# Graph network with expert layers: the second graph weight applied before or after the sum over the edges

## What was changed

The middle stage no longer multiplies by `lw`: it splits the normalised rows themselves and stores them. The last stage sums them over the edges into `agg`, transposes the sums of each node tile, multiplies them by `lw` and adds the product to the node's row. The sum of a window of 64 nodes is put together by ScalarE (first half, a copy) and VectorE (second half, an addition). The experts start two slots later, and the ring of one-hot matrices has three slots and not four. The table blocks under `apart` get a base table of their own and a version with the product, `sum_products`.

```diff
-HOTS = 4
+HOTS = 3
...
-                    elif what == "turn4":
-                        pe.wait_ge(s_xn4, tile(g, 2 * j + w))
-                        for k in range(w):
-                            for f in range(F):
-                                last = nc.tensor.transpose(bank[3][:, k * D + f * P:k * D + (f + 1) * P],
-                                                           behind(j)[:, k, f * P:(f + 1) * P], ident[:, :])
-                    else:
-                        for k in range(w):
-                            for f in range(F):
-                                last = nc.tensor.matmul(bank[3][:, k * D:(k + 1) * D], x4[:, f, k * P:(k + 1) * P],
-                                                        lws[:, f, :], start=(f == 0), stop=(f == F - 1))
...
+                def upper_rows(g):
+                    for k in range(width(g)):
+                        act.wait_ge(s_xn4, tile(g, k) + 1)
+                        nc.scalar.activation(behind(k // 2)[:, k % 2, :].bitcast(F32R), before(k), ACT.Copy).then_inc(s_upper, 1)
...
+                def lower_rows(g):
+                    for k in range(width(g)):
+                        dve.wait_ge(s_upper, tile(g, k) + 1)
+                        last = nc.vector.tensor_tensor(before(k).bitcast(F32R), before(k), behind(k // 2)[:, k % 2, :],
+                                                       ALU.subtract)
+                    last.then_inc(s_lower, 1)
...
-            AT_SUM, AT_NORM, AT_TURN, AT_LOG, AT_PICK, AT_MASK, AT_FFN = 1, 2, 3, 4, 5, 6, 7
+            AT_AGG, AT_PROD, AT_SUM, AT_NORM, AT_TURN, AT_LOG, AT_PICK, AT_MASK, AT_FFN = range(1, 10)
...
+                    if s % 2 == 1 and s < EGROUPS:
+                        m = (s - 1) // 2
+                        t, (a, b) = halves(m)[0]
+                        act.wait_ge(s_prod, s)
+                        if t >= 2:
+                            act.wait_ge(s_aturn, t - 1)
+                        nc.scalar.activation(agg[a:b, t % 2, :], window_bank(m)[a:b, :], ACT.Copy).then_inc(s_half, 1)
+                    t = tile_at(s, AT_AGG + 1)
+                    if t is not None:
+                        act.wait_ge(s_aturn, t + 1)
+                        if t:
+                            act.wait_ge(s_aprod, t)
+                        nc.scalar.activation(aggt[:, :, :], turned_sums().rearrange("p (f n) -> p f n", f=F),
+                                             ACT.Copy).then_inc(s_aturned, 1)
...
-                        pe.wait_ge(s_sum, m - 1)
+                        pe.wait_ge(s_half, m - 1)
+                    if opens and m >= 3:
+                        pe.wait_ge(s_sum, m - 2)
...
+                    t = tile_at(s, AT_PROD)
+                    if t is not None:
+                        if t == 0:
+                            pe.wait_ge(s_lw, 16)
+                        else:
+                            pe.wait_ge(s_row, t)
+                        pe.wait_ge(s_aturned, t + 1)
+                        if t:
+                            pe.wait_ge(s_xt, 2 * t)
+                        for f in range(F):
+                            last = nc.tensor.matmul(sum_product(), aggt[:, f, :], lws[:, f, :],
+                                                    start=(f == 0), stop=(f == F - 1))
+                        last.then_inc(s_aprod, 1)
...
+                    t = tile_at(s, AT_AGG)
+                    if t is not None:
+                        pe.wait_ge(s_sum, 2 * t + 2)
+                        if t >= 2:
+                            pe.wait_ge(s_oht, t - 1)
+                        for f in range(F):
+                            last = nc.tensor.transpose(turned_sums()[:, f * P:(f + 1) * P],
+                                                       agg[:, t % 2, f * P:(f + 1) * P], ident[:, :])
+                        last.then_inc(s_aturn, 1)
...
+                    m = (s - 1) // 2
+                    if s % 2 == 1 and 1 <= m < WINDOWS:
+                        t, (a, b) = halves(m)[1]
+                        dve.wait_ge(s_prod, min(s, EGROUPS))
+                        dve.wait_ge(s_half, m)
+                        nc.vector.tensor_tensor(agg[a:b, t % 2, :], window_bank(m)[a:b, :], agg[a:b, t % 2, :],
+                                                ALU.add).then_inc(s_sum, 1)
...
-                        for q, a, b in window_parts(m):
-                            dve.wait_ge(s_accin, group_of(q) * 16 + 16)
-                            last = nc.vector.tensor_tensor(row(q)[a:b, :], window_bank(m)[a:b, :], row(q)[a:b, :], ALU.add)
-                        last.then_inc(s_sum, 1)
...
+                        dve.wait_ge(s_aprod, t + 1)
+                        dve.wait_ge(s_accin, group_of(t) * 16 + 16)
+                        nc.vector.tensor_tensor(row(t), sum_product(), row(t), ALU.add).then_inc(s_row, 1)
```

More of the change, by code:

```diff
@@ L33 @@
 U = 4
-TABLES = (U, U)
+TABLES = (U, U + 1)
 EDGE_TILES = 784
@@ L940, in edge_block @@
                 h = h_tab[layer]
-                tabs = acc_tab[layer]
+                tabs = acc_tab[layer][-U:]
+                filled = TABLES[layer] - U
                 def later(i):
@@ L955, in _ @@
                         sp.wait_ge(s_zero, 1)
-                        sp.dma_start(tabs[0][ROWS:TABLE_ROWS, :], zeros[:, 0:D]).then_inc(s_clear, 16)
-                        for u in range(1, U):
+                        if not filled:
+                            sp.dma_start(tabs[0][ROWS:TABLE_ROWS, :], zeros[:, 0:D]).then_inc(s_clear, 16)
+                        for u in range(0 if filled else 1, U):
                             flat = tabs[u].rearrange("(p r) d -> p (r d)", p=P)
@@ L1088, in tables_load @@
         def tables_load(sp, g, s, layer, acc_free):
-            n = TABLES[layer]
+            n = U
+            tabs = acc_tab[layer][-U:]
             acc_free()
-            sp.dma_start(acc[:, :, :], node_rows(acc_tab[layer][0], g)).then_inc(s.load, 16)
+            sp.dma_start(acc[:, :, :], node_rows(tabs[0], g)).then_inc(s.load, 16)
             for u in range(1, n):
@@ L1095, in tables_load, with tables_add @@
                 wait_apart(sp, s.used, g * (n - 1) + u - 1)
[L1096 to L1099 removed]
+                sp.dma_start(part[:, :, :], node_rows(tabs[u], g)).then_inc(s.load, 16)
+        def tables_add(dve, g, s):
+            n = U
             for u in range(1, n):
@@ L1105, in tables_add, with sum_tables @@
             dve.wait_ge(s.used, g * (n - 1) + n - 1)
-        def sum_tables(layer):
-            tb = Tables(f"t{layer}")
-            s_back = sem(f"t{layer}_back")
+        def sum_tables():
+            tb = Tables("t0")
+            s_back = sem("t0_back")
             with nc.Block() as block:
@@ L1126, in _, with sum_products, acc_free @@
                         with dve.Fori(0, GROUPS) as g:
-                            tables_add(dve, g, tb, layer)
+                            tables_add(dve, g, tb)
+            fresh()
+        def sum_products():
+            tb = Tables("t1")
+            s_back = sem("t1_back")
+            s_lw = sem("t1_lw")
+            s_base = sem("t1_base")
+            s_turn = sem("t1_turn")
+            s_turned = sem("t1_turned")
+            s_prod = sem("t1_prod")
+            s_done = sem("t1_done")
+            with ExitStack() as c5, nc.Block() as block:
+                lws = c5.enter_context(nc.sbuf_tensor("t1_lws", [P, F, D], F32))
+                turned = c5.enter_context(nc.sbuf_tensor("t1_turned_rows", [P, GT, D], F32))
+                @block.sync
+                def _(sp):
+                    with sp.If(sp.value_load(apart[:, :], min_val=0, max_val=1) == 1):
+                        sp.dma_start(lws[:, :, :], lw.rearrange("(f p) d -> p f d", p=P)).then_inc(s_lw, 16)
+                        with sp.Fori(0, GROUPS) as g:
+                            def acc_free():
+                                wait_apart(sp, s_back, g * 16)
+                            tables_load(sp, g, tb, 1, acc_free)
+                            wait_apart(sp, tb.used, g * (U - 1) + U - 1)
+                            sp.dma_start(part[:, :, :], node_rows(acc_tab[1][0], g)).then_inc(s_base, 16)
+                            wait_apart(sp, s_done, g * GT + GT)
+                            sp.dma_start(node_rows(acc_tab[1][0], g), acc[:, :, :]).then_inc(s_back, 16)
+                        sp.wait_ge(s_back, 16 * GROUPS)
+                @block.vector
+                def _(dve):
+                    with dve.If(dve.value_load(apart[:, :], min_val=0, max_val=1) == 1):
+                        with dve.Fori(0, GROUPS) as g:
+                            tables_add(dve, g, tb)
+                            dve.wait_ge(s_base, g * 16 + 16)
+                            for k in range(GT):
+                                dve.wait_ge(s_prod, g * GT + k + 1)
+                                nc.vector.tensor_tensor(acc[:, k, :], bank[2 + k % 2][:, 0:D], part[:, k, :],
```

(68 more changed lines are left out.)

38 lines of the change are left out of this document (10 added, 28 removed).

## What the kernel has to compute

```python
def _L1_gnn_ref(x, edge_src, edge_dst, edge_val, weight, bias):
    h = x @ weight
    msgs = edge_val[:, None] * h[edge_src]
    agg = jax.ops.segment_sum(msgs, edge_dst, num_segments=N_NODES)
    return agg + bias
...
x = x + _L0_gnn_ref(_layernorm(x, axis=-1), src, dst, edge_weight, ...)
x = x + _L0_ffn_ref(_layernorm(x, axis=-1)[None], ...)[0]     # 8 experts, all of them, gated
x = x + _L1_gnn_ref(_layernorm(x, axis=-1), src, dst, edge_weight, ...)
x = x + _L1_ffn_ref(_layernorm(x, axis=-1)[None], ...)[0]     # 32 experts, the best one
```

## The kernel as it stood

| what | us |
| --- | --- |
| median of 3 runs (lowest, highest) | 2987.5 (2977.49, 2990.97) |
| the profiled execution, its own time | 2990.56 |
| its span | 2988.5 |
| TensorE busy (matmul) in the span | 2609.3, 87% |
| VectorE, ScalarE, GpSimd busy | 2165.1, 1523.3, 1945.0 |
| middle stage, 1400 to 1600: TensorE, VectorE, ScalarE, GpSimd busy | 190.54, 156.04, 170.40, 150.34 |
| between the stages, 1840 to 1860: TensorE busy | 4.90 |
| last stage, 2400 to 2600: TensorE, VectorE, ScalarE, GpSimd busy | 187.52, 150.05, 30.37, 153.43 |
| after the last gather, 2900 to 2988: TensorE busy | 83.59 |
| gathers of the middle stage: 784, mean 1239 ns; idle before them | 971.7 busy; 303.4, of it issue 215.1 |
| gathers of the last stage: 784, mean 1021 ns; idle before them | 800.6 busy; 238.6, of it issue 231.9 |
| granted TensorE clock, 1860 to 1900 and 2100 to 2900 (1.00 is 2.4 GHz) | 0.59; 0.99 to 1.00 |

### One profiled run, no edit

The page is one execution under the profiler, slowest core; times in us unless marked ns, Lnnn a source line. Parts: engine busy times, 40 slices in busy tenths (PEclk is TensorE's granted clock), DMA queues, the critical chain, the costliest instruction groups (busy, mean ns, idle before and its releaser), DMA issues. The chain is left out here.

```text
span 2988.5 us, 51246 instructions
## 1 busy us (share of the span) xinstructions
PE 2609.3 (87%) x17748; PEld 2354.9 (79%) x17748; DVE 2165.1 (72%) x5121; ACT 1523.3 (51%) x3161; POOL 1945.0 (65%) x1696
## 2 busy tenths in 40 slices
PE   5799935799999999999999995478999999999999
PEld 5789825788888888888888884477888888888888
DVE  8898836577777877778777754767777777777762
ACT  4477636788888888888888752101111111111111
POOL 0455558777777777777777401877777777777760
PEclk9999956799999999999999997679999999999999
DMA  2133354332333233233233202888888888888860
GB/s 74 6 79 78 92 139 144 94 97 81 105 108 109 79 109 108 80 107 108 83 105 110 69 19 85 217 200 208 215 215 215 215 215 207 209 214 215 215 178 15
DMA packets 241562, 390.08 MB, mean 131 GB/s; under 512 B 43258, under 2 KB 114834, under 8 KB 241042
## 3 DMA queue, kind: packets, MB, share of 16 engines
q0 software_dynamic: 163072, 310.24, 40.2%
q1 hardware_dynamic: 77940, 74.90, 7.9%
q10 hardware_dynamic: 288, 1.61, 0.1%
HBM read 343.43 MB, written 43.19 MB: 129 GB/s over the span
## 5 line engine op out<-in xcount | busy, mean ns | idle before, releaser
L1335 POOL DMA_INDIRECT f_got<-h_tab,list_cols x784 | 971.7, 1239 | 303.4 <-issue 215.1
L2031 POOL DMA_INDIRECT n_got<-h_tab,edge_cols x784 | 800.6, 1021 | 238.6 <-issue 231.9
L2083 ACT ACTIVATE n_hrh<-bank 128x512 fp32r<-128x512 f32 (+1 forms) x208 | 119.2, 573 | 888.6 <-PE bank L2149 888.6
L1630 DVE TENSOR_TENSOR f_hlo<-edge_cols,f_hhi 128x1024 fp32r<-128x1024 f32 (+1 forms) x208 | 242.1, 1164 | 304.3 <-ACT f_hhi L1425 304.0
L1514 PE MATMUL bank<-f_mhi,f_hot 128*128 128x256 f32 x1168 | 322.5, 308 | 101.5 <-DVE f_mlo L1624 101.5
L1395 ACT ACTIVATE f_got<-f_got,list_cols 128x256 f32<-128x256 f32 x784 | 333.8, 497 | 133.5 <-DMA f_got<-h_tab,list_cols 132.8
L2128 PE MATMUL bank<-n_got,n_hot_h 128*128 128x256 f32 x784 | 247.3, 315 | 140.8 <-DMA n_got<-h_tab,edge_cols 60.5
L1420 ACT ACTIVATE edge_cols<-bank,f_shf,f_scl 128x512 f32<-128x512 f32 (+1 forms) x416 | 295.6, 745 | 140.7 <-PE bank L1326 110.1
L1514 PEld LDWEIGHTS bank<-f_mhi,f_hot 128*128 128x128 f32 x1168 | 241.2, 207 | 115.1 <-issue 110.3
L1515 PE MATMUL bank<-f_mlo,f_hot 128*128 128x256 f32 x1168 | 311.7, 299 | 0.0
L2128 PEld LDWEIGHTS bank<-n_got,n_hot_h 128*128 128x128 f32 x784 | 157.1, 200 | 184.4 <-issue 92.9
(11 more groups left out here) (334 smaller groups left out, 7330.1 us busy)
## 6 DMA issues: line engine op xcount, KB each, us to landing
f_got<-h_tab,list_cols POOLq DMA_INDIRECT x784
n_got<-h_tab,edge_cols POOLq DMA_INDIRECT x784
h_tab<-acc SPq DMA_DIRECT2D x37, 128.0 KB
edge_cols<-in_w SPq DMA_DIRECT2D x16, 256.0 KB, 3.3
xn<-acc_tab SPq DMA_DIRECT2D x8, 512.0 KB, 6.0
n_rows<-acc_tab SPq DMA_DIRECT2D x8, 512.0 KB, 5.8
out_rows<-n_rows SPq DMA_DIRECT2D x8, 512.0 KB, 4.9
acc<-in_x SPq DMA_DIRECT2D x4, 896.0 KB, 7.7
```

What stands on the lines that cost most here:

```text
L1335: nc.gpsimd.indirect_dma_start(got[:, s % RING0, u, :], None, h_tab[0], bass.IndirectOffsetOnAxis(gidx0[:, s * U + u:s * U + u + 1], 0), b ...
L1630: nc.vector.tensor_tensor(hlo[l][:, :, 0:w], rl[:, :, 0:w], hhi[l][:, :, 0:w].bitcast(F32), ALU.subtract).then_inc(s_lo[l], 1)
L2031: nc.gpsimd.indirect_dma_start(got[:, s % RING, u, :], None, h_tab[1], bass.IndirectOffsetOnAxis(gidx[:, s * U + u:s * U + u + 1], 0), bou ...
```

## Expected

Taking TensorE, busy 190.5 of 200 us, to bound the middle stage and GpSimd's gathers to run the last without pause, it summed 2987.5 - 45 + 25 to about 2967 us, range 2935 to 3003 us.

## On the chip

Run time stayed within half a per cent, up by 0.20%.

The kernel after takes 2995.2 us, the kernel before 2989.9 us (medians of 42 runs each, side by side). The ratio is 1.0020, with a 95% interval of 1.0014 to 1.0027. The forecast was 2967 us; the change gives nothing and costs 0.2%.

What follows compares the result with a forecast made beforehand.

Steps and rivals of the forecast that it cites:

- 45 us of gain in the middle stage: Middle stage: of 65 us of products and transposes leaving busy TensorE, 45 us saved, the last group's product at its end included.
- 25 us of cost in the last: Last stage: 15 us for filled TensorE gaps, 7 for two later slots, 3 for slow clock and empty blocks.
- way to the other side: Middle stage held by chain gather, ScalarE, VectorE: gains 20 us; last stage TensorE-bound, grows 45: 3012 us; slower chance 0.18.
- 49.7 + 8.0 + 7.2 = 65 us: TensorE work moved from middle to last stage: products 49.7 us, transposes 8.0 and 7.2 us, total unchanged by the move.
- part of 3: Last stage: 3 us for the slow clock at its start and for the empty blocks.
- 7 had been put: Behind the last gather: TensorE alone sets the end, so experts starting two slots later cost about 7 us.
- the 15 us: Last stage: new work mostly fills TensorE's gaps, so waits can no longer be absorbed; 15 us added.

## Afterwards

### Why the prediction was wrong

In this part the gather phase is the time from the first to the last gather of the middle stage. The forecast was 2967 us, with 45 us of gain in the middle stage and 25 us of cost in the last; measured were 2995.2 us against 2989.9 before, and in the traces 14.4 us of gain and 16.1 of cost.

- **The main cause.** The middle stage was read as one that TensorE paces, because TensorE was busy 95% of it. It does not pace it. With TensorE's old transposes and products put back alone, its busy time in 800 us rose again from 734.8 to 759.3 us, while the 16 slots in which one group of four node tiles is worked took 106.5 us instead of 106.1, and the gather phase took 1278.7 us, where two traces without that work had 1270.9 and 1277.4. In the gather phase, taking the work away had only made TensorE idle: 65.4 us of waits for VectorE in those 800 us, 41.0 before. What holds the stage is the gathers on GpSimd: with half of them left out the gather phase of the kernel before fell from 1273.6 to 1203.9 us. That is 69.7 us, while the gathers were busy 506.5 us less, so other work takes over soon behind them.
- **The step that failed.** The prediction said that GpSimd's 55.2 us of waits for free buffers in 800 us mean that "the gathers can go faster once TensorE does", and counted on 45 us. The gather phase gave 2.7 us. GpSimd was busy 611 us and in issue 134 us of the 800, so 93% of the stretch was its own time, which less work on TensorE does not shorten. The remaining 7% did not go either. Over the whole stage GpSimd waited 88.3 us before, 87.5 with the old work put back, and 72.0 and 84.5 us in two traces with that work gone, where its gathers took 10.2 and 5.7 us longer than before. Those waits end with VectorE's subtraction of the lower messages. The prediction named this as its way to the other side and gave it too small a chance; there the middle stage gives back 20 us, and it gave back 14.4. The other half of that way, a last stage bound by TensorE that grows by 45 us, did not come (16.1).
- **A second cap stood behind the first.** The prediction let ScalarE and VectorE "exchange copies from PSUM for copies of about the same size", at no cost. Their busy time bears that out (VectorE 619.1 and 622.3 us of 800, ScalarE 678.3 and 678.1), but the order changed: the change splits four tiles at once, with four subtractions of about 0.4 us in VectorE's queue in front of the messages that TensorE needs next; before, there were two at a time. With half the gathers left out of both kernels, the gather phase before and after differed by only 3.9 us. With the split moved behind the messages as well, on ScalarE and VectorE, it fell by another 17.0 us. With all gathers in place the same move gave nothing (1271.4 against 1270.9 us). So only with both caps gone did the phase become 20.9 us shorter than that of the kernel before with half its gathers. How much of this is the work taken from TensorE was not isolated, since the kernel before kept its own order.
- **The size of the work.** The prediction added up the busy time of the groups that move, 49.7 + 8.0 + 7.2 = 65 us for products and transposes. What left is read from the whole middle stage, from its first gather to the first of the last stage (before, then after):

```profile
412.20:1859.00 1446.80, 1282.98 (x7870) 1152.08 (x7870) 1031.33 (x1758) 1129.20 (x1810) 974.14 (x789) 0.94 0.31 96
...
413.10:1845.50 1432.40, 1233.23 (x7576) 1107.17 (x7576) 1030.43 (x1758) 1123.68 (x1809) 984.36 (x789) 0.94 0.32 96
```

  TensorE was busy 49.8 us less, and 46.1 us more again with the work put back. In the last stage the same work added 41.0 us. The sum by groups overstates it by some 15 us, because a matmul's span overlaps those of its neighbours: in the trace before, products of 0.38 us start 0.22 us apart. The 24.2 us by which TensorE's busy time fell in the 800 us from 800 to 1600 can't be scaled up to the stage. That stretch lost 164 matmuls in the trace (4762 to 4598) although it had held 192 products and transposes, since more of the other work falls into it after the change, and it leaves out the end of the stage.
- **The end of the stage** gave 11.7 us and was counted within the 45, as work that nothing overlaps. The place was right, the reason was not. With the matmuls put back and nobody waiting for them it still took 161.9 us, against 161.5 without and 173.2 before. What had cost time is the round from TensorE to ScalarE, back to TensorE, to ScalarE and to VectorE.
- **The last stage** was read rightly in that the gathers set its pace and the product went into TensorE's gaps (37.1 us in 600 before, 21.3 after), and two more slots are paid for at the end. The sum of 25 us was 16.1 in the traces: 8.1 between the gathers, where 15 and part of 3 had been put, and 8.0 at the end, where 7 had been put. The mechanism of the 15 us was wrong. They were put down to waits that TensorE can no longer absorb, but the 8.1 us are longer gathers: GpSimd was busy with them 800.6 us before and 808.9 after, and in all eight traces of this case the time from first to last gather of the last stage is that busy time and 239.6 to 240.0 us more. With the product left out it took 2.8 us less between the gathers and 1.7 us less at the end.
- **What stays open** is why those gathers got longer. Between its first and last gather the last stage took 1040.5 and 1039.2 us in the two kernels with the old order, 1048.6 to 1056.1 us in the five with the new one and the product, and 1045.8 us with the new order and no product. Whether the new place of the half sums in VectorE's queue, the three slots of one-hot matrices, or both do it was not tried.

### What to carry to other kernels

An engine that is 95% busy is not thereby the one that sets the pace. Here GpSimd's busy and issue time together filled 93% of the stage and TensorE's busy time 95%; by busy time alone GpSimd was the least loaded of the four (76%, VectorE 77%, ScalarE 85%). The shares did not decide it; leaving out or putting back the work of one engine did. A wait of the other engine is worth something only if the work that you remove is what its releaser was waiting for. When work moves off an engine, look at what its consumers now do in one piece, and at what they keep waiting in their queues. Price moved matmuls by the change of the engine's busy time over the whole stage, not by the group's own sum. And where a stage grows, look first whether its pacing engine waits longer or works longer.

### What the runs showed of the hardware

A gather's instruction on GpSimd takes 1.00 to 1.02 us in the median, mostly with 0.30 us of issue in front, whether it fetches rows of 1 KB (middle stage) or 2 KB (last stage). But in the middle stage its mean is 1.25 us (1.24 before the change), and the long ones go together with VectorE instructions that read two tiles from SBUF. GpSimd's and VectorE's timelines of the kernel after:

```profile
1098.85 2.81 POOL L1403 DMA_INDIRECT f_got<-h_tab,list_cols  x1 [0.30 <-issue]
1101.97 1.01 POOL L1403 DMA_INDIRECT f_got<-h_tab,list_cols  x1 [0.30 <-issue]
...
1098.43 1.21 DVE L1684 TENSOR_TENSOR f_hlo<-edge_cols,f_hhi 128x1024 fp32r<-128x1024 f32 x1
1099.56 1.22 DVE L1678 TENSOR_TENSOR f_mlo<-f_got,f_mhi 128x1024 fp32r<-128x1024 f32 x1
```

The gather that begins at 1098.85 ends 0.88 us behind the second subtraction, as if it had begun its own microsecond only there. It is so for most of the long ones in that trace: of the 230 gathers of the middle stage that took over 1.3 us, 213 ended 0.84 to 0.96 us behind the end of a VectorE `tensor_tensor` of over 0.9 us with both inputs in SBUF; of the 522 that took up to 1.1 us, 67 did. Above its median the stage's gathers took 187 us together. The Trainium skill, page "SBUF — State Buffer", section "Who interferes with whom", says that GpSimd and VectorE share a pair of SBUF ports, that a VectorE instruction with two SBUF inputs contends with a GpSimd instruction that reads SBUF, and that the later one waits until the pair is free. The trace agrees in that the gather takes longer (2.81 us against a median of 1.015), but not in who waits: this gather began 0.71 us before the second subtraction and still ended behind it. The same section infers that a `tensor_tensor` does not stall the writing of descriptors for a DMA; the gathers here do get longer beside one, and for them the measurement decides. That the ports are the cause was not tested by a run, nor whether the middle stage gets shorter when VectorE leaves the gathers alone.

Something like it is seen in small in the last stage, where building the one-hot matrices stands over the gather. These VectorE instructions read only one tile from SBUF, and two values for each partition:

```profile
2642.48 1.75 POOL L2100 DMA_INDIRECT n_got<-h_tab,edge_cols  x1 [0.30 <-issue]
2644.53 1.01 POOL L2100 DMA_INDIRECT n_got<-h_tab,edge_cols  x1 [0.30 <-issue]
...
2642.38 1.10 DVE L2339 TENSOR_SCALAR n_hot_h<-list_cols,rel_f,edge_cols 128x128 fp32r<-128x128 f32 x4
2643.40 1.10 DVE L2339 TENSOR_SCALAR n_hot_l<-list_cols,rel_f,edge_cols 128x128 fp32r<-128x128 f32 x4
```

Of the gathers that started from 2080 to 2880, 4 of 610 took over 1.1 us before, 23 of 603 after and 18 of 607 without the product. Added up, what the gathers of that stretch took above 1.0 us each was 4.7, 13.9 and 8.6 us. This is about the growth of the stage. Which of the changes to VectorE's work lengthens them is not shown.
